# Inverse roots by a GpSimd power, decay clipping on ScalarE, and x1 and the query in the mixer's PSUM bank

**Profile.** How to read it: one execution, slowest core, us unless ns; L and a number is a source line. 1 busy time by engine, 2 the same in 40 slices (tenths; PEclk the granted TensorE clock), 3 DMA queues, 4 the chain that set the end, 5 groups by cost and what they waited for, 6 DMA issues and landing times.

```text
span 559.8 us, 8042 instructions
## 1 busy us (share of the span) xinstructions
PE 400.4 (72%) x2463; PEld 282.0 (50%) x2463; DVE 287.9 (51%) x812; ACT 231.2 (41%) x500; POOL 277.8 (50%) x450
## 2 busy tenths in 40 slices
PE   2994455776968887877588788484149999999800
PEld 1662344554635554544345453242138888888600
DVE  4655342475558565455346473324215665555444
ACT  2673233122545543324336466240105555555433
POOL 1741999565636524103255565332255666665342
PEclk9996566556559585556555657556559999999955
DMA  9733104044142130301604041100121111112062
GB/s 298 253 114 106 55 3 133 22 128 128 30 131 84 43 112 4 96 21 48 184 25 141 25 142 25 28 2 12 32 90 35 47 48 49 49 48 37 25 155 75
DMA packets 45209, 43.13 MB, mean 77 GB/s; under 512 B 4561, under 2 KB 39441, under 8 KB 45041
## 3 DMA queue, kind: packets, MB, share of 16 engines
q1 hardware_dynamic: 39248, 35.64, 21.3%
q0 software_dynamic: 3520, 5.38, 3.9%
q10 hardware_dynamic: 2400, 1.61, 1.0%
HBM read 27.96 MB, written 14.39 MB: 76 GB/s over the span
## 4 chain that ended last, share of the span: by engine, by line
PE 57%; DVE 14%; POOL 9%; issue 7%; DMA 7%; ACT 5%; SPq 1%; ACTq 0%; POOLq 0%; DVEq 0%
PE banks L812 10%; PE banks L723 8%; PE banks L710 6%; PE banks L834 4%; PE banks L687 4%; PE banks L823 3%; DVE nm L1026 3%; ACT probs_all L1351 3%; PE banks L637 3%; PE banks L565 3%; PE banks L733 3%; POOL cs_wide L1483 2%; POOL table_dram L1552 2%; PE banks L835 2%; PE banks L657 2%
## 5 line engine op out<-in xcount | busy, mean ns | idle before, releaser
L1026 DVE TENSOR_REDUCE nm<-banks 128x4 f32<-128x1024 f32 x64 | 78.2, 1222 | 43.4 <-PE banks L687 43.3
L1351 ACT ACTIVATE probs_all<-banks 128x1024 f32<-128x1024 f32 x64 | 65.4, 1022 | 75.2 <-PE banks L710 74.8
L1552 POOL DMA_INDIRECT table_dram<-rest,place_u x32 | 31.4, 981 | 77.2 <-DVE place_u L1121 69.9
L812 PE MATMUL banks<-w_split,scores_in 128*128 x234 | 64.0, 411 | 0.7 <-ACT scores_in L1395 0.7
L710 PE MATMUL banks<-scores_in 32*128 32x256 f32 x256 | 45.9, 450 | 16.6 <-ACT probs_all L1351 10.6
L723 PE MATMUL banks<-probs_all,vals 128*9 128x256 f32 x512 | 55.6, 577 | 0.0
L1577 POOL DMA_INDIRECT y_dram<-avT,scatter_u x39 | 38.2, 981 | 34.8 <-DVE avT L1179 34.8
L1483 POOL TENSOR_SCALAR cs_wide<-cs_wide,cs 128x128 f32<-128x128 f32 x64 | 45.5, 726 | 19.1 <-DMA cs_wide<-cs_dram 19.1
L1161 DVE TENSOR_TENSOR ctx_in<-ctx_in,banks 128x512 f32<-128x512 f32 x39 | 26.9, 689 | 47.6 <-ACT ctx_in L1401 47.6
L687 PE MATMUL banks<-scores_in 32*128 32x256 f32 x256 | 40.9, 412 | 13.4 <-DVE nm L1026 6.9
L1570 POOL DMA_INDIRECT scores_in<-x_dram,gather_i x39 | 37.5, 961 | 19.3 <-issue 11.3
(11 more groups left out here) (236 smaller groups left out, 783.8 us busy)
## 6 DMA issues: line engine op xcount, KB each, us to landing
cs_wide<-cs_dram SPq DMA_DIRECT2D x16, 256.0 KB, 4.1
scores_in<-k_dram SPq DMA_DIRECT2D x32, 128.0 KB, 2.8
scores_in<-q_dram SPq DMA_DIRECT2D x32, 128.0 KB, 3.7
ctx_in<-in_L_ffn_w SPq DMA_DIRECT2D x16, 256.0 KB, 2.7
k_dram<-split_qk SPq DMA_DIRECT2D x8, 256.0 KB, 2.5
q_dram<-split_qk SPq DMA_DIRECT2D x8, 256.0 KB, 2.2
ctx_in<-in_L_ffn_wo SPq DMA_DIRECT2D x8, 256.0 KB, 2.9
x_in<-in_x SPq DMA_DIRECT2D x4, 256.0 KB, 5.3
```

The lines of the kernel that those rows point to most:

```text
L812: m = TE.matmul(bank(2 * slot + j), xT[:, i % XT, xh, :], all_weights[:, c + j * FF:][:, bass.ds(expert_at[i], FF)], start=n == 0, stop=n ...
L1026: V.tensor_reduce(most, MAXIMA.rearrange("p (j k q) -> p j k q", j=2, k=TPS), AX_X, ALU.max, negate=True).then_inc(s["nmax"], 1)
L1351: C.activation(probs(n).rearrange("p j k q -> p (j k q)"), EXPS, ACT.Exp, scale=SCALE).then_inc(s["probs"], 1)
L1552: G.indirect_dma_start(table_dram[:, :], bass.IndirectOffsetOnAxis(ap=place_u[:, i:i + 1], axis=0), rest[:, CODES.start + n:CODES.start + ...
```

**Timings so far.**

- median of 3 runs: 562.33 us (558.99 to 564.88)
- the profiled execution's own time: 561.16 us
- its span in the trace: 559.8 us
- busy: TensorE, VectorE, ScalarE, GpSimd: 72%, 51%, 41%, 50% of the span
- granted TensorE clock, mean: 0.692

**Reference program.**

```python
def mixer(x):
    h = (x - mean(x)) * rsqrt(var(x) + 1e-6) * ln_w + ln_b
    z, xs, Bc, Cc, dt = split(h @ W_in)          # silu, softplus, rope on the way
    Lmat = exp(segsum(dt * A))                   # exp(cs[l] - cs[s]) for s <= l
    y = ((Cc @ Bc.T) * Lmat) @ (xs * dt) + state_part + xs * D
    y = y * silu(z)
    y = y * rsqrt(mean(y * y) + 1e-6) * rms_w
    return x + y @ W_out

x1 = layernorm(x + mixer(x))                     # eps 1e-5
x2 = layernorm(x1 + softmax(q(x1) @ k(ctx).T / sqrt(8)) @ v(ctx) @ Wo.T + bo)
out = layernorm(x2 + experts(x2, top2(x2 @ gate)))
```

**Patch.**

- Roots: the Newton steps on VectorE and GpSimd and the first guesses on ScalarE are gone. GpSimd adds the epsilon and raises the sum to the power -0.5 with one `tensor_tensor` against a tile of -0.5. For the RMS norm the factor 256 of the mean goes into the projection's weights.
- Decays: `mask_decays` on GpSimd, min(cs_l - cs_s, 0), is gone. ScalarE takes relu(cs_s - cs_l), a positive part for each of the four heads, in front of the exponential, which now has the scale -1.
- Banks: the transpose of x1 and the query's product go from `MISC` to `MIX`.
- Lags: query, x1 and its norm come one step earlier, the residual one later, the stages of x2 one earlier; the loads of the cumulative sums two later.

The diff, cut to its core (declarations, tiles and unchanged lines are left out):

```diff
@@ -55,9 +55,9 @@
...
 GROUP = 4
-LAGS = (("query", 12), ("turn_x1", 11), ("mix_norm", 10), ("mix_residual", 7), ("mix_project", 6), ("turn_mixed", 5))
+LAGS = (("query", 11), ("turn_x1", 10), ("mix_norm", 9), ("mix_residual", 8), ("mix_project", 6), ("turn_mixed", 5))
 TILE_LAGS = (("mix_square", 4), ("mix", 2), ("mix_matrix", 1), ("mix_exps", 0), ("scale_inputs", -2),
-             ("mask_decays", -3), ("load_sums", -6))
+             ("load_sums", -4))
...
@@ -151,9 +150,8 @@
...
     (lambda b: (("gate_top", b), ("choose", b)), 8),
-    (whole("split_x2"), 7),
-    (whole("x2_norm"), 6),
-    (whole("ln2"), 5),
+    (whole("split_x2"), 6),
+    (whole("x2_norm"), 5),
...
@@ -660,18 +659,17 @@
...
                 q.wait_ge(s["x1"], TPS * b + 2)
-                q.wait_ge(s["score"], GROUP)
-                misc.wait()
-                for k in range(TPS):
-                    m = TE.transpose(MISC[:, k * P:(k + 1) * P], x1[:, TPS * b + k, :], ident)
+                mix_bank.wait()
+                for k in range(TPS):
+                    m = TE.transpose(MIX[:, k * P:(k + 1) * P], x1[:, TPS * b + k, :], ident)
                 m.then_inc(s["x1_t"], 1)
-                misc.freed_at(s["x1T"], b + 1)
+                mix_bank.freed_at(s["x1T"], b + 1)
...
             def query(b):
-                misc.wait()
+                mix_bank.wait()
                 q.wait_ge(s["x1T"], b + 1)
-                TE.matmul(MISC[:, S:2 * S], wq[:, :], x1T[:, :], start=True, stop=True).then_inc(s["q_mm"], 1)
-                misc.freed_at(s["split_lo"], B + b + 1)
+                TE.matmul(MIX[:, S:2 * S], wq[:, :], x1T[:, :], start=True, stop=True).then_inc(s["q_mm"], 1)
+                mix_bank.freed_at(s["split_lo"], B + b + 1)
...
@@ -861,42 +859,18 @@
...
-            def newton(y, v, u, w, steps, last):
-                for n in range(steps):
-                    own.step(V.tensor_tensor(u, y, y, ALU.mult))
-                    own.settle()
-                    own.step(V.tensor_tensor(w, u, v, ALU.mult))
-                    own.settle()
-                    own.step(V.tensor_scalar(u, w, -0.5, 1.5, ALU.mult, ALU.add))
-                    own.settle()
-                    if n + 1 < steps or last is None:
-                        own.step(V.tensor_tensor(y, y, u, ALU.mult))
-                        own.settle()
-                    else:
-                        V.tensor_tensor(y, y, u, ALU.mult).then_inc(last, 1)
-
-            def input_stats(t0, t1):
-                for t in range(t0, t1):
-                    q.wait_ge(a[f"rows{t // 4}"], 16)
+            def norm_inputs(g):
+                tt = range(4 * g, 4 * g + 4)
+                q.wait_ge(a[f"rows{g}"], 16)
+                for t in tt:
...
                 own.settle()
-                for t in range(t0, t1):
-                    own.step(V.bn_aggr(mv[:, t, :], stats[:, t, :]))
-                own.settle()
-                yv, u, v, w = rstd[:, t0:t1], rs_u[:, t0:t1], rs_v[:, t0:t1], mv[:, t0:t1, 1]
-                own.step(V.tensor_scalar(v, w, 1e-6, None, ALU.add))
-                own.settle()
-                own.step(V.tensor_single_scalar(u.bitcast(I32), v.bitcast(I32), 1, ALU.arith_shift_right))
-                own.settle()
-                V.tensor_scalar(yv.bitcast(I32), u.bitcast(I32), -1.0, float(0x5F3759DF), ALU.mult, ALU.add).then_inc(s["var"], 1)
-
-            def norm_inputs(g):
-                input_stats(4 * g, 4 * g + 4)
+                for t in tt:
+                    V.bn_aggr(mv[:, t, :], stats[:, t, :]).then_inc(s["var"], 1)
...
                     return
-                q.wait_ge(s["var"], 1)
-                newton(rstd[:, 0:4], rs_v[:, 0:4], rs_u[:, 0:4], mv[:, 0:4, 1], 3, None)
-                for t in range(4):
+                q.wait_ge(s["rstd"], 1)
+                for t in tt:
...
@@ -1008,13 +982,13 @@
...
                 for k in range(TPS):
-                    V.tensor_scalar(x1[:, TPS * b + k, :], r1[:, bb, k, :], mv1[:, bb, k, 0:1], nw[:, 0, bb, k:k + 1],
+                    V.tensor_scalar(x1[:, TPS * b + k, :], r1[:, bb, k, :], mv1[:, bb, k, 0:1], rs1[:, bb, k:k + 1],
...
                 q.wait_ge(s["split_hi"], B + b + 1)
-                V.scalar_tensor_tensor(split_qk[:, slot, 1, :], MISC[:, S:2 * S], kv[:, B_Q],
+                V.scalar_tensor_tensor(split_qk[:, slot, 1, :], MIX[:, S:2 * S], kv[:, B_Q],
...
@@ -1054,6 +1028,7 @@
...
                 q.wait_ge(s["x1b"], b + 1)
+                q.wait_ge(s["x2"], TPS * b)
...
@@ -1063,20 +1038,11 @@
...
-            def ln2(b):
-                if b < B - 1:
-                    return
-                q.wait_ge(s["ln2_var"], TPS * (b + 1))
-                V.tensor_scalar(nw2[:, 3, :], mv2[:, :, 1], 1.0, 1e-5, ALU.mult, ALU.add).then_inc(s["ln2_in"], 1)
-                q.wait_ge(s["ln2_in"], b + 1)
-                q.wait_ge(s["ln2_guess"], b + 1)
-                newton(nw2[:, 0, :], nw2[:, 3, :], nw2[:, 1, :], nw2[:, 2, :], 1, s["ln2"])
-
...
                 for k in range(TPS):
-                    V.tensor_scalar(x2[:, TPS * b + k, :], r2[:, k, :], mv2[:, k, 0:1], nw2[:, 0, k:k + 1],
+                    V.tensor_scalar(x2[:, TPS * b + k, :], r2[:, k, :], mv2[:, k, 0:1], rs2[:, k:k + 1],
...
@@ -1213,35 +1179,19 @@
...
                     for t in range(4 * g, 4 * g + 4):
-                        V.bn_aggr(mv[:, t, :], stats[:, t, :]).then_inc(s["ln2_var"], 1)
-            hl = slice(8, 16)
-            v = mv[:, hl, 1]
-            q.wait_ge(s["ln2_var"], NT + NT)
-            q.wait_ge(s["ln2_in"], B + 1)
-            V.tensor_scalar(v, v, 1.0, 1e-5, ALU.mult, ALU.add).then_inc(s["ln2_in"], 1)
-            q.wait_ge(s["ln2_guess"], B + 2)
-            newton(rstd[:, hl], v, rs_u[:, hl], rs_v[:, hl], 1, None)
-            own.step(V.tensor_tensor(rs_u[:, hl], mv[:, hl, 0], rstd[:, hl], ALU.mult))
-            own.settle()
-            q.wait_ge(s["ln2"], B + 1)
-            V.tensor_scalar(rs_u[:, hl], rs_u[:, hl], -1.0, None, ALU.mult).then_inc(s["ln2"], 1)
+                        V.bn_aggr(mv[:, t, :], stats[:, t, :]).then_inc(s["end_var"], 1)
+            q.wait_ge(s["end_ln"], 2)
...
                 V.tensor_scalar(x2[:, t, :], x2[:, t, :], mv[:, t, 0:1], rstd[:, t:t + 1],
-                                ALU.subtract, ALU.mult).then_inc(s["out_dve"], 1)
+                                ALU.add, ALU.mult).then_inc(s["out_dve"], 1)
...
             q = Queue(nc.scalar)
-            own = Own(q, s["own_a"])
...
             C.preload_act_table_set("silu_and_others")
-
-            def guess(y, v, u, signal, scale=1.0, add=None):
-                own.step(C.activation(u, v, ACT.Ln, scale=scale, bias=0.0 if add is None else eps[:, add:add + 1]))
-                own.settle()
-                C.activation(y, u, ACT.Exp, scale=-0.5).then_inc(signal, 1)
...
@@ -1291,10 +1241,15 @@
...
             def mix_exps(t):
-                q.wait_ge(s["diff"], NH * (t + 1))
+                wide = cs_wide[:, t % 4]
+                q.wait_ge(a[f"cs{t % 4}"], 16 * (t // 4 + 1))
+                q.wait_ge(s["steps_a"], DEC_SET)
+                for h in range(NH):
+                    C.activation(wide[:, h], wide[:, h], ACT.Relu, scale=-1.0, bias=cs[:, t, h:h + 1]).then_inc(s["fall"], 1)
+                q.wait_ge(s["fall"], NH * (t + 1))
                 q.wait_ge(s["y_mm"], t - 2)
-                C.activation(decay[:, t % 3].rearrange("p h l -> p (h l)"), cs_wide[:, t % 4].rearrange("p h l -> p (h l)"),
-                             ACT.Exp).then_inc(s["decay"], 1)
+                C.activation(decay[:, t % 3].rearrange("p h l -> p (h l)"), wide.rearrange("p h l -> p (h l)"),
+                             ACT.Exp, scale=-1.0).then_inc(s["decay"], 1)
...
@@ -1309,27 +1264,17 @@
...
                 q.wait_ge(s["sq"], t)
-                C.activation(ysq[:, :], y[:, b % 2, k, :], ACT.Square, accum_out=ss[:, 0, b % 2, k:k + 1]).then_inc(s["sq"], 1)
+                C.activation(ysq[:, :], y[:, b % 2, k, :], ACT.Square, accum_out=ss[:, b % 2, k:k + 1]).then_inc(s["sq"], 1)
...
             def turn_mixed(b):
-                bb = b % 2
...
                 C.activation(yT[:, :, :, :].rearrange("p k c l -> p (k c l)"), MIX, ACT.Identity).then_inc(s["yT"], 1)
-                q.wait_ge(s["sq"], TPS * (b + 1))
-                q.wait_ge(s["rms"], b - 1)
-                guess(ss[:, 1, bb], ss[:, 0, bb], ss[:, 2, bb], s["rms_guess"], 1.0 / DI, EPS_MIX)
-
-            def mix_residual(b):
-                bb = b % 2
-                q.wait_ge(s["ln1_var"], TPS * (b + 1))
-                q.wait_ge(s["ln1"], b - 1)
-                guess(nw[:, 0, bb], mv1[:, bb, :, 1], nw[:, 1, bb], s["ln1_guess"], 1.0, EPS_LN1)
...
                 q.wait_ge(s["q_mm"], b)
-                C.activation(x1T[:, :], MISC[:, 0:S], ACT.Identity).then_inc(s["x1T"], 1)
+                C.activation(x1T[:, :], MIX[:, 0:S], ACT.Identity).then_inc(s["x1T"], 1)
...
@@ -1362,11 +1307,6 @@
...
```

(144 more changed lines are left out.)

**Outcome.** The kernel now needs 0.82% more time.

| | before | after |
|---|---|---|
| median of 30 runs | 561.72 us (557.8 to 568.15) | 566.34 us (561.44 to 570.13) |
| ratio, 95% interval | | 1.0082 (1.0056 to 1.0107) |
| span of the profiled execution | 559.8 us | 562.1 us |
| granted TensorE clock, mean | 0.692 | 0.679 |

The changed kernel is 0.8% slower. Executions of one kernel differ with the granted clock: the changed kernel took from 561.44 us (clock 0.690) to 570.13 us (0.662).

The account below looks back on a forecast made before the run. The prediction took GpSimd to bound the kernel between 54 and 84 us. Its terms, -10 - 1.8 - 2.5 + 1.5 + 1 = -11.8 us, gave 550.5 us, range 542 to 558.

Parts of the forecast that it names:

- the term for the middle: Where mixer and exponentials share ScalarE and x1, query and mixer queue for one bank: 1 us taken as lost.
- the stretch from 54 to 84 us: Before the attention: GpSimd's load falls from 28.96 to about 13 us, the stage takes about 20 instead of 30 us.
- front and stage together: First inverse roots, 1.8 us saved, and the GpSimd-bound work before the attention, 10 us saved.
- the front: First inverse roots at the kernel's start: VectorE's 3 us step replaced by GpSimd's estimated 1.2 us, 1.8 us saved.
- the last batch's power: Last batch's second norm, now on GpSimd, can only run after the previous batch's place writes: 1.5 us lost.
- From the reading back of the experts' results to the end: Kernel's end: ScalarE's last four normalisations no longer wait 1.25 us for VectorE's root, first eight start earlier: 2.5 us saved.
- The way to a slower time that the prediction named: Powers of several microseconds, in 30 places on GpSimd, and positive parts before ScalarE's exponentials eat the gain: 568 us; slower 0.05.

**Why the prediction was wrong.**

**The main cause.** The kernel is slower because x1's transpose and the query's product share a PSUM bank with the mixer's state, transposes and projection. TensorE, which works in order, then waits for ScalarE and VectorE to empty the bank: 8.6 us for the query's second half and 3.5 us for the copy of x1's transpose, none of it in the kernel before. With these two products alone put back into the attention's bank the changed kernel took 553.61 us against 560.61 before (0.9811, interval 0.9756 to 0.9867), where the changed kernel stands at 566.34 against 561.72 (1.0082). Part of this difference is clock: in runs at a granted clock of 0.678 and 0.679 the two took 555.50 and 562.96 to 563.44 us, 7 to 8 us apart, and the kernel before, at 0.678, 559.50 to 561.86. With the bank and the mixer's lags moved on the kernel before it took 571.58 us against 565.43.

**The step that failed** is the term for the middle. The prediction took 1 us as lost where mixer, exponentials, x1 and query meet, "now queue for one bank" among the reasons. From the first maximum to the last exponential the kernel went from 275.25 to 288.35 us: 13.1 us lost. The mechanism was named and not priced, though the prices were to be had from the trace before: for each sequence two evacuations that nothing overlaps any more, 0.38 us of ScalarE for x1 with its handoffs, 0.47 and 0.48 us of ScalarE and VectorE for the query with theirs. The trace after shows waits of mostly 0.57 and 1.18 us, 1.75 together, and seven sequences make 12 us. That this is nearly the 13.1 is in part chance. With the two products put back the stretch took 281.63 us, so 6.7 us of it went with the bank. The other 6.4 stayed, and with them TensorE's longer busy time for the same 1,372 matmuls (213.82 us before, 222.12 after, 222.69 with the products put back, at granted clocks of 0.58, 0.56 and 0.55). For the clock the prediction had no term; whether the change lowers it, no run separates.

**The other terms held.**

- GpSimd bound the stretch from 54 to 84 us, and without the decays its load fell from 28.96 to 15.76 us (13 expected). The first maximum came at 89.27 instead of 100.23 us: 11.0 us, where front and stage together were forecast at 11.8. With the decays alone put back it came at 96.66.
- At the front the first normalisation starts 1.66 us earlier (1.8 forecast).
- From the last exponential to the first transposes of the experts (the second one, at 414.00 us before and 417.68 after) it takes 40.1 instead of 38.5 us: 1.5 lost, as forecast, since the last batch's power stands behind the place writes in GpSimd's queue.
- From the reading back of the experts' results to the end it takes 24.3 instead of 26.2 us: 1.9 saved (2.5 forecast).
- With 0.5 us more in the experts, -11.0 + 13.1 + 1.5 - 1.9 + 0.5 gives 2.2, the difference of the two profiled spans (562.1 less 559.8).

**The way to a slower time that the prediction named was not the one.** It needed a power of several microseconds; the power on 128x2 takes 0.72 us, about as long as the Newton steps that it replaces (four of 0.20 us). Positive parts ahead of the exponentials are not the main cause either: the run with the bank put back kept them.

**The new lags are not shown as a second cause.** With the mixer's lags alone put back the changed kernel took 561.62 us against 560.61 before (1.0004, interval 0.9950 to 1.0059), which looks like a gain over 1.0082. One step earlier, the loads of the keys of the seventh sequence stand ahead of the maxima's rows in SyncE's queue, and TensorE waits 2.6 us for these rows. But at nearly the same clocks the lags of before were once slower (563.89 us at 0.682 against 561.77 to 562.20 at 0.681 to 0.684) and once faster (559.34 at 0.689 against 561.44 at 0.690). And with the products in the attention's bank the new lags keep such a wait (2.9 us) and lose nothing: 553.61 us against 556.15 with the old ones.

**What stays open.** That the head start is worth its 11 us at the end is not shown. With the products in the attention's bank and the decays back on GpSimd, the first maximum came 9.5 us later than with them on ScalarE (96.49 against 86.97 us), and the kernel took 551.67 us against 565.43 before, by the medians no worse than 553.61 against 560.61 on another chip. In the mixer's bank the same step back cost 1.1% (1.0195 against 1.0082). Whether the positive parts in ScalarE's queue, or the lower granted clock of that middle (0.55 against 0.57), give the time back, no run separates. Nor was it separated what the powers and what the lags bring in the run at 551.67 us.

**What to carry to other kernels.**

An engine that works in order can pay for every shared buffer: before a product moves to another PSUM bank, list the bank's users in the order of that engine and add up, for each neighbour, the evacuation that must end in between; here 1.75 us for each sequence, 12.1 in all, were as much as the head start of 11.0 us. The sum of such waits is a first price and not yet the kernel's: with the bank put back alone, 7 to 8 us came back at the same clock. A head start in one stage may not last to the end: walk through the stage that follows with the same care, its in-order queues first. Changes that travel together should be priced one by one, since a wrong one can hide the gain of the others: without the bank the measured ratios to the kernel before were 0.9811 with the new lags and 0.9934 with the old. And before small differences between kernels are read, compare runs at the same granted clock.

**What the runs showed of the hardware.**

The power on GpSimd costs by column. Groups of the kernel after:

```profile
L1432 POOL TENSOR_TENSOR rms<-ss,minus_half 128x2 f32<-128x2 f32 x8 | 5.7, 718 | 0.7
...
L1396 POOL TENSOR_TENSOR rstd<-rs_u,minus_half 128x4 f32<-128x4 f32 x4 | 4.1, 1023 | 0.3
...
L1533 POOL TENSOR_TENSOR rstd<-rs_u,minus_half 128x8 f32<-128x8 f32 x2 | 3.3, 1669 | 0.2
```

Two columns take 0.72 us, four 1.02 and eight 1.67, so each further column takes about 0.16 us (1.67 less 1.02, over four), where a product of 128x2 or 128x8 took 0.20 us on the same engine. For two columns a power takes about as long as one Newton step of four instructions (0.79 us in the kernel before); for eight it takes more, 1.67 us against 1.37.

The time of one kernel moves with TensorE's granted clock, the mean over the span: the changed kernel took 561.44 us at 0.690, 563.44 at 0.679 and 570.13 at 0.662, and with x1 and the query put back into the attention's bank 545.50 at 0.703 and 555.50 at 0.678.
